# Attention scores of four heads issued together, and a longer lag for ScalarE's copies

### Which function is being tuned?

```python
qkv = h @ W                                    # (16, 512, 3*128), split into q, k, v and 4 heads
mask = jnp.where(adj == 0, -jnp.inf, 0.0)
scores = jnp.einsum('bhid,bhjd->bhij', q, k) / np.sqrt(HEAD_DIM) + mask
attn = jax.nn.softmax(scores, axis=-1)
out = jnp.einsum('bhij,bhjd->bhid', attn, v)   # heads joined again to 128 columns
x = _layernorm(x + out, axis=-1)
```

### Which lines change?

All four heads' scores of the next row tile are issued together, behind the first turn of a row tile, once all four maxima of the current row tile are done. `maximum` waits for the scores of all four heads. On ScalarE the copy of a turned unit stands behind the exponential two units later, where it was one; the second last unit's copy moves into the next batch.

```diff
-            def scores(b, u, it, p):
-                if it == 0 and p == 0:
+            def scores(b, u, it):
+                if it == 0:
                     e.wait_ge(f_qc, b + 1)
                     e.wait_ge(f_kc, b + 1)
-                e.wait_ge(f_sc, b * UNITS + it * HEADS + 2 * p + 2)
-                for hd in (2 * p, 2 * p + 1):
+                e.wait_ge(f_sc, b * UNITS + it * HEADS + HEADS)
+                for hd in range(HEADS):
                     hp = slice(hd * HD, (hd + 1) * HD)
                     e.matmul(sbank[hd][:, :], qT[u][hp, it * P:(it + 1) * P], kT[u][hp, :], start=True,
                              stop=True).then_inc(f_s, 1)
...
             def body(b, u, first, last):          # TensorE
                 for it in range(T):
                     for p in range(2):
-                        if it + 1 < T:
-                            scores(b, u, it + 1, p)
-                        elif not last:
-                            scores(b + 1, 1 - u, 0, p)
                         turn(b, it * HEADS + 2 * p)
+                        if p == 0 and it + 1 < T:
+                            scores(b, u, it + 1)
+                        elif p == 0 and not last:
+                            scores(b + 1, 1 - u, 0)
                         turn(b, it * HEADS + 2 * p + 1)
...
             def body(b, u, first, last):          # ScalarE
                 for n in range(UNITS):
                     prob(b, u, n)
-                    if n and not by_vector(n - 1):
-                        turned(b, n - 1)
+                    if n == 0 and not first:
+                        turned(b - 1, UNITS - 2)
+                    if n >= 2 and not by_vector(n - 2):
+                        turned(b, n - 2)
...
             def maximum(b, u, n):                 # VectorE
                 g = b * UNITS + n
-                e.wait_ge(f_s, g + 2 - n % 2)
+                e.wait_ge(f_s, g + HEADS - n % HEADS)
```

More of the change, by code:

```diff
@@ L1719, in l3_tensor @@
             values(0)
-            for p in range(2):
-                scores(0, 0, 0, p)
+            scores(0, 0, 0)
             batches(e, body)
@@ L1783, in l3_scalar @@
             batches(e, body)
+            turned(B - 1, UNITS - 2)
             o_copy(B - 1)
```

### Where does the old version spend its time?

The page is one execution under the profiler, slowest core; times in us unless marked ns, Lnnn a source line. Parts: engine busy times, 40 slices in busy tenths (PEclk is TensorE's granted clock), DMA queues, the critical chain, the costliest instruction groups (busy, mean ns, idle before and its releaser), DMA issues. The chain is left out here.

```text
span 4771.4 us, 88918 instructions
## 1 busy us (share of the span) xinstructions
PE 3835.7 (80%) x27514; PEld 2563.1 (54%) x27514; DVE 3088.5 (65%) x12822; ACT 1245.8 (26%) x4316; POOL 1308.8 (27%) x5439
## 2 busy tenths in 40 slices
PE   6549999999999999999999998999600036778887
PEld 2238888877777766666655444454300023545554
DVE  4555555555555555556777996999999962335555
ACT  1212222222222223323332221222100001136666
POOL 0015555555666666664333000000000000000000
PEclk8869999999999999999999999999855558988998
DMA  1000000000000000000000000000000000000000
GB/s 37 26 22 2 2 2 2 2 2 2 2 2 2 2 2 2 2 1 2 1 1 1 0 0 0 0 0 0 0 0 0 0 8 4 0 2 10 5 8 14
DMA packets 29914, 20.24 MB, mean 4 GB/s; under 512 B 2672, under 2 KB 28784, under 8 KB 29552
## 3 DMA queue, kind: packets, MB, share of 16 engines
q1 hardware_dynamic: 29552, 15.80, 1.1%
HBM read 11.61 MB, written 4.19 MB: 3 GB/s over the span
## 5 line engine op out<-in xcount | busy, mean ns | idle before, releaser
L314 PE MATMUL bank<-below,ones 128*128 128x320 f32 (+2 forms) x1274 | 516.6, 487 | 0.0
L203 PEld LDWEIGHTS bank<-QX,v_col 128*128 128x128 f32 x2550 | 322.4, 189 | 312.9 <-DVE QX L504 294.5
L908 PE MATMUL bank<-junk,fm 128*128 128x512 f32 x1024 | 460.3, 592 | 0.0
L203 PE MATMUL bank<-PW 128*128 128x128 f32 (+13 forms) x2978 | 437.2, 281 | 1.2 <-DVE PW L534 0.4
L203 PE MATMUL bank<-QX,v_col 128*128 128x128 f32 x2550 | 411.9, 291 | 21.1 <-ACT v_col L289 6.3
L203 PEld LDWEIGHTS bank<-PW 128*128 128x128 f32 x2978 | 381.6, 190 | 48.6 <-DVE PW L534 44.2
L203 PE MATMUL bank<-sc,ones 128*128 128x128 f32 x1532 | 333.4, 300 | 33.6 <-ACT arena L276 23.3
L2006 PE MATMUL bank<-stats,ones 128*128 128x1 f32 x2 | 0.6, 348 | 443.7 <-DVE stats L1314 443.7
L331 PE MATMUL bank<-X,arena 128*2 128x128 f32 x7392 | 320.3, 274 | 21.6 <-DVE X L551 8.0
L908 PEld LDWEIGHTS bank<-junk,fm 128*128 128x128 f32 x1024 | 194.6, 190 | 244.9 <-issue 244.9
L478 DVE RECIPROCAL sc<-bank 128x1 f32<-128x1 f32 x383 | 64.4, 168 | 395.0 <-PE bank L203 395.0
(11 more groups left out here) (485 smaller groups left out, 8656.1 us busy)
## 6 DMA issues: line engine op xcount, KB each, us to landing
xs<-in_x SPq DMA_DIRECT2D x32, 256.0 KB, 2.9
out_dram<-arena SPq DMA_DIRECT2D x16, 256.0 KB, 2.3
adj<-in_adj SPq DMA_DIRECT2D x1, 1024.0 KB, 5.8
junk<-in_level_masks SPq DMA_DIRECT2D x1, 896.0 KB, 4.4
arena<-in_L_gnn_alpha_train SPq DMA_DIRECT2D x1, 256.0 KB, 2.9
arena<-in_L_gnn_b SPq DMA_DIRECT2D x4, 64.0 KB, 5.8
arena<-in_L_gnn_W SPq DMA_DIRECT2D x1, 192.0 KB, 2.2
w1raw<-in_L_gnn_W SPq DMA_DIRECT2D x1, 128.0 KB, 4.9
```

Source lines behind the costliest of these rows:

```text
L203: return e.matmul(o, weights, m, **kw)
L314: e.matmul(bank[7][:, 0:width], ones[:, :], below[:, 0, 0:width], start=True, stop=True)
L908: mm = e.matmul(bank[4 + k][:, :], hN[:, k, t, :], BT[:, t, :], start=False, stop=(t == T - 1))
```

### How fast was the old version?

| what | value |
|---|---|
| time, median of 3 runs | 4766.4 us (4763.2 to 4768.65) |
| profiled execution: own time, span | 4773.34 us, 4771.4 us |
| granted TensorE clock over the span | 0.909 |
| busy in the 371 us from 4400: PE, DVE, ACT | 317.85, 213.99, 233.00 us |
| mean busy in 40 us there: PE, DVE, ACT | 35.32, 23.78, 25.89 us |
| granted clock in the stretches of 40 us from 4400 to 4720 | 0.84 to 0.96 |
| start of the queries' product (L1633), and eight batches later | 4458.56 us, 4714.60 us |

### What happened to the run time?

The changed kernel takes 4813.86 us (median of 4 runs, 4811.14 to 4817.18) against 4766.97 us (4763.2 to 4768.65): 1.01 times, 95% interval 1.0082 to 1.0117. It is slower by 47 us; 24 were forecast.

What follows compares the result with a forecast made beforehand. TensorE, 88% busy in attention, looked like the bound. Batches of 32.3 against 32.0 us add some 5 us, slow spells 19: 4766 + 5 + 19 = 4790 us, range 4745 to 4828.

Steps and rivals of the forecast that it cites:

- TensorE can lose about 70 us: Attention scores: four heads together take no longer than two, freeing about 1.1 us per row tile, 70 us at most.
- Each row tile becomes a ring through VectorE's copy and maxima: Attention: next scores need all four maxima, with VectorE's copy between; roughly 6.0 us per tile, 10.9 in the worst.
- the end of a batch makes the first round worst: First round of a batch: 5.45 us to back's end, then 5.4 for division, join, moments and maxima: 10.9 us.
- the sum of the ring: Attention, per batch: 10.9 + 6.9 + 7.8 + 6.0 = 31.6, plus about 0.7, giving 32.3 against 32.0 us.
- slow spell: TensorE slows after a longer idle gap; one more per batch, about 1.2 us each, 19 us in all.
- the term for `roots` and `leave`: Attention: work in every second batch, put at about 0.7 us per batch.
- ScalarE's waits fed the chain only in part: ScalarE's waits for turns, 84.6 us in 280, mostly go, but only partly set the attention stage's pace.
- Strongest way to the other side: Attention: shorter ring, TensorE still the bound, half of its 70 us arrives: 4731 us; faster given 0.25.

### Why the prediction had the direction, and the size by half

The main cause of the measured outcome is a ring between TensorE and VectorE: the scores of a row tile now wait for all four maxima of the tile before, and VectorE has other work between those maxima that itself waits for TensorE: the copy of the last turned head, and the division and sums that end a batch. TensorE's waits for maxima ahead of scores grew from 13.2 to 60.9 us in 280, and the kernel became 47 us slower. Two moves of VectorE's work out from between the maxima, with the scores still at once, took the changed kernel from 4813.86 to 4686.9 us; the end of a batch alone was worth 83 us of that, the copy of the last turned head alone 39. The change also puts the scores behind a turn and lets the first maximum wait for all four heads; what these two cost by themselves was not measured.

- "TensorE can lose about 70 us": right. It lost 66 us of busy time, and four heads' scores took 1.14 us where two took 1.13. None of it reached the end: over the attention TensorE's idle time grew from 71.4 to 175.6 us.
- "Each row tile becomes a ring through VectorE's copy and maxima, and the end of a batch makes the first round worst": right in mechanism, by the two moves above. With the four heads' scores at once and ScalarE's old lag the kernel took 4815.12 us, the whole loss. A round here is the time from one row tile's scores to the next.
- The step that failed is the sum of the ring. It put a batch at 32.3 us, or 33.5 with a slow spell of 1.2; measured were 34.91. The rounds were forecast at 10.9, 6.9 + 1.2 for the slow spell, 7.8 + 0.7 for the work of every second batch (`roots` and `leave`), and 6.0 us; they took 11.39, 8.58, 8.62 and 6.32.
- In the worst round a link was left out. The forecast put `back` 5.45 us behind the scores; it ended 5.88 us behind them. Two banks hold the turned rows, so the turn of the fourth head waits for the copy of the second, and with the lag of two that copy (0.58 us) stands behind the exponential of the fourth. With the four scores at once and the old lag, `back` ended 5.32 us behind the scores and the round took 10.84 us.
- In the fourth tile's round the term for `roots` and `leave` was too small and the rest too large: the round took 7.4 us in batches without them and 9.7 to 10.0 in those with them, so they are worth about 1.2 us a batch where 0.7 was put. What made the other two rounds 0.3 and 0.5 us longer than put stays open.
- That the 1.4 us missing per batch, times 16, make 22 us, about the miss of 23 (24 us forecast, 47 measured), is in part chance. In the profiled executions 14 batches lost 2.8 us each, 40 us in all; the distance from the first queries' product to the second, which the forecast took for a batch like the others, became 5 us shorter, and the spans differ by 37.8 us and not by 47.
- "ScalarE's waits fed the chain only in part", and the sum gave the lag nothing. In the changed kernel that is right in the net: 4813.86 us with it, 4815.12 without. Alone, with the scores still in pairs, the lag is worth 48 us (4722.55 against 4770.71); there TensorE's idle time in the attention fell by 20 us, and the same TensorE work took 34 us less at a higher granted clock. So those waits were in part on the path before the change, and the change is a gain of 1% and a loss that swallows it and adds 1%.
- "One more slow spell of TensorE per batch", 19 of the 24 us forecast: the spell came where it was put, behind the long wait (scores 2.09 us instead of 1.14), but not as one more. Of the 64 weighings 14 took over 1.6 us after the change and 19 before, and over the same 400 us the granted clock is 0.89 in both. So the loss came through the ring, which the forecast put at only 5 us and whose worst rounds now hold a spell, and not through an added one. The wait of 1.5 us from which the forecast took the spell does not bring it every time: with the lag alone that wait stands in almost every batch, and 7 of 64 weighings were slow.
- "Strongest way to the other side: the ring is shorter and TensorE stays the bound": not in this kernel. It took the two moves to shorten the ring.

### What carries over to other kernels?

When work of one engine is bundled behind a later event, list everything that the releasing engine does before that event, and follow each of those items back: if one of them waits for work that the bundled engine issues after the bundle, there is a ring, and where it is longer than the engines' own work its length is the new period, whatever the bundle saved. Then the cheap repair is in the order of the releasing engine: what releases goes first, copies and ends of the last batch go behind it. And time the halves of a change apart: here one half was worth 1% and could not be seen beside the other. The bundle itself need not be given up: with its ring shortened by both moves the kernel took 4686.9 us, against 4701.51 with the scores in pairs, the longer lag and the end of a batch later. Pairs with both moves were not run.

### What did the runs show of the hardware?

A long wait of TensorE cost twice in this stage. Behind each of the 15 waits of about 4.8 us in the changed kernel the eight score instructions took 2.09 us instead of 1.14, and in one batch the first turn behind them took 1.11 instead of 0.66, which fits the lower of the clock's two levels (1.2 of 2.4 GHz) in place of the higher. Where VectorE's end of a batch was moved, the granted clock over the same 400 us rose from 0.89 to 0.96, and to 0.98 with both moves.

How much of a gain is clock and how much is waiting can be estimated from TensorE's busy and idle time, from the first queries' product to the end of the span (worked out from the traces; us):

| kernel | stage | busy | idle |
|---|---|---|---|
| before the change | 531.2 | 459.8 | 71.4 |
| longer lag alone | 476.7 | 425.3 | 51.4 |
| longer lag, end of a batch later | 450.8 | 407.5 | 43.3 |
| changed kernel | 568.4 | 392.8 | 175.6 |
| changed, old lag | 564.9 | 391.6 | 173.3 |
| changed, last copy later | 526.4 | 385.7 | 140.7 |
| changed, end of a batch later | 487.3 | 358.4 | 128.9 |
| changed, both moves | 438.5 | 351.2 | 87.3 |

The first three issue the scores in pairs, the others all four at once; within each group TensorE's work is the same, so less busy time goes with a higher clock. From the changed kernel, the later end took 34 us off the busy and 47 off the idle time, both moves 42 and 88. With pairs the later end took only 8 us off the idle time. The ends of TensorE's instructions are modelled in the profile, so the split is an estimate.
